# Norm row signed before it is spread, last residual added by VectorE, and a new order of work

### What does this kernel compute?

```python
q = (x @ w_q + b_q).reshape(b, t, HEADS, HEAD_DIM)
kv = (x @ w_down + b_down) @ w_up + b_up          # latent of 64
q = _rmsnorm(q, qn_w); k = _rmsnorm(k, kn_w)
q = _apply_rotary(q, emb); k = _apply_rotary(k, emb)
# selection: the 64 best causal keys of each row, from head 0, 64 dims
s = jnp.where(tri, -jnp.inf, jnp.einsum('bhqd,bhkd->bhqk', qs, ks) / math.sqrt(SEL_DIM))
idx = jax.lax.top_k(s, SEL_TOPK)[1]
...
scores = jnp.tanh(q @ k.T / math.sqrt(HEAD_DIM) / SOFTCAP) * SOFTCAP
attn = jax.nn.softmax(scores + alibi + amask)
y = attn @ v
gate = jax.nn.sigmoid(y @ gate_w + gate_b)
x = _layernorm(x + (y * gate) @ w_o + b_o)
x = _layernorm(x + gelu(x @ w1q.T + b1) @ w2q.T + b2)   # ternary w1q, w2q
```

### What was edited?

The norm weight row is spread over the partitions for the rotation tables. Before, TensorE did this in five products, two of them with a row of minus ones. Now VectorE multiplies the row's first partner halves by -1 in place (`sign_norm_row`) and one product spreads it. The second residual, x1, was added into the accumulating banks by two products with the identity; now VectorE adds it in PSUM after the layer bias (`second_residual`), and `second_layer` waits for that. The banks 5 and 7 are exchanged between the hidden pieces and the second accumulator. The first query head is loaded and projected before the latent. All five lists (SyncE's loads, TensorE, ScalarE, VectorE, GpSimd) have a new order; the diff shows the parts of TensorE's and VectorE's that matter most.

```diff
-        H_BANKS = (2, 3, 6, 5)
-        f_ps = (ps[:, 4, 0:DIM], ps[:, 7, 0:DIM])
+        H_BANKS = (2, 3, 6, 7)
+        f_ps = (ps[:, 4, 0:DIM], ps[:, 5, 0:DIM])
...
-            x_half(1)
+            first_up_weights()
+            queries()
             row_trig()
             x_half(0)
-            queries()
+            x_half(1)
             key_trig()
+            wq_rest(1)
+            identity()
             layer_rows()
-            first_up_weights()
-            wq_rest(1)
             up_weights()
-            identity()
             wq_rest(2)
+            wq_rest(3)
             causal()
+            wq_rest(4)
+            distance()
+            residual_rows()
+            gate_weights()
             out_weights()
-            wq_rest(3)
-            distance()
             off_diagonal()
-            wq_rest(4)
-            gate_weights()
             ffn_weights()
...
-                pe.wait_ge(norm_in, 16)
-                def own(ap):
-                    return ap.rearrange("p (w s d) -> p w s d", w=2, s=2)[:, :, 0, :]
-
-                def partner(ap, c, w):
-                    return ap.rearrange("p (w s a c i) -> p w s a c i", w=2, s=2, a=2, c=2)[:, w, 1, :, c, :]
-                mm(own(norm_ps), ones[0:1, :], own(nrow), True, True)
-                for w in range(2):
-                    for c in range(2):
-                        m = mm(partner(norm_ps, c, w), (minus_ones, ones)[c][0:1, :], partner(nrow, c, w), True, True)
-                m.then_inc(norm_spread, 1)
+                pe.wait_ge(norm_signed, 1)
+                mm(norm_ps, ones[0:1, :], nrow[:], True, True).then_inc(norm_spread, 1)
...
-                if j == 0:
-                    pe.wait_ge(yq_done, HEADS)
-                mm(f_ps[j], onesr[:], brow[:, DIM:2 * DIM], True, False)
-
-            def second_residual(j):
-                mm(f_ps[j], ident, x1[:, j, :], False, False)
+                pe.wait_ge((yq_done, yn_done)[j], HEADS)
+                mm(f_ps[j], onesr[:], brow[:, DIM:2 * DIM], True, False).then_inc(bias_spread, 1)
...
             def second_layer(g, j):
 
                 pe.wait_ge(hlo_done, g + 1)
+                if g == 0:
+                    pe.wait_ge(res_added, j + 1)
                 for part in range(2):
                     m = mm(f_ps[j], hr[:, g % HSLOTS, part, P * j:P * (j + 1)], w2q[:, g, :], False, part == 1 and g == NF - 1)
...
             warm_up(15)
             norm_rows()
+            project_first()
             latent(0)
             latent(1)
-            project_first()
             project_keys(1)
             project_keys(2)
             project(3)
...
             turn(1)
             project_keys(5)
             turn(2)
-            values_of(0)
+            project(6)
             selection_scores(0)
             selection_scores(1)
-            project(6)
+            values_of(0)
             project(7)
-            scores(0)
             values_of(1)
-            turn(3)
-            turn(4)
             project_keys(8)
             project(9)
+            turn(3)
             project(10)
-            scores(1)
+            turn(4)
+            scores(0)
             values_of(2)
+            project(12, 0)
             project_keys(11)
-            project(12, 0)
             turn(5)
             values_of(3)
...
             project(12, 1)
+            scores(1)
+            project(13)
             turn_mask(0)
             turn_mask(1)
-            project(13)
+            scores(2)
             turn(6)
+            scores(3)
             values(0)
-            scores(3)
+            turn(7)
+            values(1)
             turn_y(0)
-            values(1)
+            pair_scores(4)
...
             layer_bias(0)
             turn_x1()
             layer_bias(1)
-            second_residual(0)
-            second_residual(1)
             first_layer(0, 0)
             first_layer(1, 0)
+            first_layer(2, 0)
             first_layer(0, 1)
             first_layer(1, 1)
+            first_layer(2, 1)
             first_layer(3, 0)
-            first_layer(2, 0)
-            first_layer(2, 1)
+            first_layer(3, 1)
             first_layer(4, 0)
-            first_layer(3, 1)
             first_layer(4, 1)
             first_layer(5, 0)
+            first_layer(6, 0)
+            second_layer(0, 1)
+            second_layer(0, 0)
...
+            def sign_norm_row():
+
+                dve.wait_ge(norm_in, 16)
+                first = nrow[:].rearrange("p (w s a c i) -> p w s a c i", w=2, s=2, a=2, c=2)[:, :, 1, :, 0, :]
+                nc.vector.tensor_scalar(first, first, -1.0, None, ALU.mult).then_inc(norm_signed, 1)
...
+            def second_residual(j):
+
+                dve.wait_ge(x1_done[j], 1)
+                dve.wait_ge(bias_spread, j + 1)
+                nc.vector.tensor_tensor(f_ps[j], f_ps[j], x1[:, j, :], ALU.add).then_inc(res_added, 1)
...
+            sign_norm_row()
             row_table(0)
             row_table(1)
-            key_table(0)
-            key_table(1)
             rotated_cos(dve, nc.vector, 0)
             rotated_sin(dve, nc.vector, 0)
             rotated_sum(dve, nc.vector, 0)
+            key_table(0)
+            key_table(1)
             rotated_cos(dve, nc.vector, 1)
             rotated_sin(dve, nc.vector, 1)
+            rotated_sum(dve, nc.vector, 1)
             rotated_cos(dve, nc.vector, 2)
-            rotated_sum(dve, nc.vector, 1)
             rotated_sin(dve, nc.vector, 2)
             rotated_sum(dve, nc.vector, 2)
+            layer_bias_low()
             rotated_cos(dve, nc.vector, 3)
-            layer_bias_low()
             rotated_sin(dve, nc.vector, 3)
             rotated_cos(dve, nc.vector, 4)
             rotated_sin(dve, nc.vector, 4)
             store_selection(0)
...
-            rotated_cos(dve, nc.vector, 9)
+            unit_scaled(dve, nc.vector, 7)
             distances(0)
             distances(1)
+            rotated_cos(dve, nc.vector, 8)
             biased(0)
-            rotated_cos(dve, nc.vector, 8)
+            biased(1)
             rotated_sin(dve, nc.vector, 8)
-            biased(1)
             lower_part(5)
+            lower_part(6)
+            biased(2)
             normalise(0)
-            unit_scaled(dve, nc.vector, 7)
-            biased(2)
-            lower_part(6)
-            normalise(1)
-            rotated_sin(dve, nc.vector, 9)
             lower_part(7)
             biased(3)
...
+            ternary(7)
             statistics(0, 0)
             statistics(0, 1)
             deviation(0, 0)
             deviation(0, 1)
             normalised(0, 0)
             normalised(0, 1)
-            ternary(7)
+            second_residual(0)
+            second_residual(1)
```

More of the change, by code:

```diff
@@ L282, in layer_program @@
         norm_in = sem("norm_in")
+        norm_signed = sem("norm_signed")
         norm_spread = sem("norm_spread")
@@ L334, in layer_program @@
         out_mm = sem("out_mm")
+        bias_spread = sem("bias_spread")
+        res_added = sem("res_added")
         fabs_done = sem("fabs_done")
@@ L856, in _ @@
             turn(2)
-            values_of(0)
+            project(6)
             selection_scores(0)
             selection_scores(1)
-            project(6)
+            values_of(0)
             project(7)
-            scores(0)
             values_of(1)
-            turn(3)
-            turn(4)
             project_keys(8)
             project(9)
+            turn(3)
             project(10)
-            scores(1)
+            turn(4)
+            scores(0)
             values_of(2)
+            project(12, 0)
             project_keys(11)
-            project(12, 0)
             turn(5)
             values_of(3)
-            scores(2)
             project(12, 1)
+            scores(1)
+            project(13)
             turn_mask(0)
             turn_mask(1)
-            project(13)
+            scores(2)
             turn(6)
+            scores(3)
             values(0)
-            scores(3)
+            turn(7)
+            values(1)
             turn_y(0)
-            values(1)
+            pair_scores(4)
+            turn(8)
             gate(0)
-            turn(7)
             values(2)
             turn_y(1)
-            turn(8)
-            pair_scores(4)
+            values(3)
             gate(1)
+            pair_scores(6)
             turn(9)
-            values(3)
-            pair_scores(6)
             turn_y(2)
+            values(4)
+            gate(2)
             output(0)
+            turn_y(3)
+            turn(10)
             output(1)
-            turn(10)
-            gate(2)
-            values(4)
+            values(5)
             pair_scores(8)
-            turn_y(3)
-            values(5)
             gate(3)
             turn(11)
-            pair_scores(10)
+            values(6)
             turn_y(4)
@@ L909, in _ @@
             gate(4)
-            values(6)
-            turn(12)
```

(265 more changed lines are left out.)

24 lines of the change are left out of this document (5 added, 19 removed).

### What did one profiled run look like?

One profiled execution on the slowest core, in us unless ns is written; L12 is line 12 of the kernel. 1 busy time (PEld: TensorE's weight loads), 2 busy tenths in 40 slices (PEclk: granted clock), 3 DMA queues, 4 the chain that ended last, 5 costly groups with the idle time before them and its releaser, 6 DMA issues.

```text
span 123.8 us, 2311 instructions; the slowest of 8 cores (122.2 to 123.8 us)
## 1 busy us (share of the span) xinstructions
PE 116.9 (94%) x723; PEld 98.0 (79%) x723; DVE 93.5 (76%) x237; ACT 76.8 (62%) x230; POOL 64.1 (52%) x67
## 2 busy tenths in 40 slices
PE   6999899999999997999999999999999999999960
PEld 6994664476665596999999999998999988799950
DVE  2006697999999999889799988688758535486972
ACT  0912896499989687984787865596456332626500
POOL 8784578999958993899748044260313100030021
PEclk9999999999999999999999999999999999999999
DMA  3889998980000059800000000000000000000002
GB/s 101 180 205 249 366 367 279 310 318 40 0 0 3 0 177 283 301 9 0 0 5 0 0 3 0 5 0 0 0 0 0 5 0 0 0 0 5 3 0 85
DMA packets 3630, 10.21 MB, mean 82 GB/s; under 512 B 929, under 2 KB 1761, under 8 KB 3106
## 3 DMA queue, kind: packets, MB, share of 16 engines
q1 hardware_dynamic: 3184, 10.03, 26.4%
q10 hardware_dynamic: 434, 0.03, 0.2%
HBM read 9.79 MB, written 0.26 MB: 81 GB/s over the span
## 4 chain that ended last, share of the span: by engine, by line
PE 76%; DMA 7%; DVE 7%; SPq 3%; issue 2%; ACT 2%; POOLq 0%; POOL 0%; DVEq 0%
PE psum L573 68%; DMA x_queries_T_and_w_q<-in_x_wq 7%; PE psum L685 4%; PE psum L772 3%; DVE softcapped L1388 2%; SPq L498 1%; DVE distance L1379 1%; SPq L488 1%; DVE rotated L475 1%; ACT squares L1007 1%; DVE rotation_terms L442 1%; DVE rotation_terms L456 1%; DVE qT_hi_lo L1393 0%; DVE kT_hi_lo L1393 0%; POOLq L141 0%
## 5 line engine op out<-in xcount | busy, mean ns | idle before, releaser
L573 PE MATMUL psum<-V_and_twos,probs 128*128 128x129 f32 x192 | 24.1, 276 | 0.3 <-ACT probs L1077 0.3
L573 PEld LDWEIGHTS psum<-V_and_twos,probs 128*128 128x128 f32 x192 | 23.2, 192 | 0.9 <-ACT probs L1077 0.5
L467 POOL TENSOR_TENSOR rotated<-rotation_terms 128x512 f32<-128x512 f32 (+1 forms) x11 | 14.5, 1317 | 11.4 <-PE psum L685 5.7
L1388 DVE SCALAR_TENSOR_TENSOR softcapped<-distance,softcapped 128x640 f32<-128x640 f32 x16 | 16.3, 1036 | 0.1
L573 PE MATMUL psum<-x_queries_T_and_w_q 128*128 128x512 f32 (+2 forms) x40 | 15.8, 518 | 0.3 <-DMA x_queries_T_and_w_q<-in_x_wq 0.3
L573 PE MATMUL psum<-w_o,y_gated 128*128 128x256 f32 x64 | 15.7, 381 | 0.1
L1700 POOL TENSOR_SCALAR rope_tables<-x_queries_T_and_w_q,w_half_scale 128x512 f32<-128x512 f32 x4 | 7.3, 1824 | 15.8 <-DVE ternary_weights L1417 7.0
L1007 ACT ACTIVATE squares<-psum 128x128 bf16<-128x128 f32 x48 | 13.1, 325 | 3.0 <-PE psum L573 2.8
L1077 ACT ACTIVATE probs<-softcapped 128x640 f32<-128x640 f32 x16 | 11.8, 739 | 4.3 <-DVE softcapped L1388 4.0
L1704 POOL TENSOR_TENSOR ln_rstd<-ln_var,minus_half 128x1 f32<-128x1 f32 x4 | 2.2, 559 | 22.5 <-DVE ln_var L1459 22.5
L573 PEld LDWEIGHTS psum<-w_o,y_gated 128*128 128x128 f32 x64 | 11.6, 190 | 1.8 <-DVE y_gated L1439 0.5
(11 more groups left out here) (113 smaller groups left out, 252.5 us busy)
## 6 DMA issues: line engine op xcount, KB each, us to landing
w_o<-in_w_o SPq DMA_DIRECT2D x1, 2048.0 KB, 14.1
x_queries_T_and_w_q<-in_w SPq DMA_DIRECT2D x2, 1024.0 KB, 8.2
x_queries_T_and_w_q<-in_x_wq SPq DMA_DIRECT2D x3, 512.0 KB, 15.0
gate_w<-in_gate_w SPq DMA_DIRECT2D x1, 1024.0 KB, 17.8
x_queries_T_and_w_q<-in_x_wq SPq DMA_DIRECT2D x2, 384.0 KB, 8.2
x_keys_T_and_w_down<-in_x_down SPq DMA_DIRECT2D x2, 288.0 KB, 5.0
distance<-in_dist SPq DMA_DIRECT2D x1, 320.0 KB, 15.1
gate_w<-in_trig SPq DMA_DIRECT2D x1, 256.0 KB, 8.1
```

The source lines that it names most:

```text
L467: ops.tensor_tensor(s, rot[:, i % 2, 0, 0:HD * n], rot[:, i % 2, 1, 0:HD * n], ALU.add).then_inc(added[i], 1)
L573: return pe.matmul(o, lhsT, rhs, start=start, stop=stop, skip_group_check=True)
L1388: nc.vector.scalar_tensor_tensor(v, D[:].rearrange("p (k c) -> p k c", c=STEP), -slope(s) / SOFTCAP, v, ALU.mult, ALU.add).then_inc(biased ...
```

### How long did it take before?

| what | value |
|---|---|
| time, median of 3 runs | 125.79 us (125.64 to 125.8) |
| profiled execution: its time, its span | 125.9 us, 123.8 us |
| cores, span | 122.2 to 123.8 us |
| busy: PE, DVE, ACT, POOL | 116.9, 93.5, 76.8, 64.1 us |
| granted clock of TensorE, all cores | 0.992 to 0.999 |
| chain that ended last | PE 76%, DMA 7%, DVE 7% |
| all waits of PE | 1.2 us for the first memset, 0.7 turn(7), 0.3 weights by DMA, 0.3 values(0) |

### What happened to the run time?

Change in run time: +0.43%.

The changed kernel took 126.31 us against 125.70 us before, medians of 18 runs each. The ratio is 1.0043, with a 95% interval of 1.0031 to 1.0055: 0.4% slower. The ratio leaves out slow executions of 128 to 144 us, four of the changed kernel and one of the kernel before, which the medians include.

The account below looks back on a forecast made before the run. TensorE was taken to bound the kernel, busy for 116.9 of 123.8 us. Start, middle and tail summed as 125.79 - 0.1 + 0.1 - 0.3 = 125.5 us, range 124.6 to 126.5 us.

Parts of the forecast that it names:

- values(0) and turn(7): TensorE's waits for VectorE at these two steps, 0.27 and 0.67 us, were to shift rather than vanish.
- the term of the middle: From the selection to turn(7): later top-k and shifted stalls of 0.94 us, counted as 0.1 us lost.
- My strongest case for slower: Later top-k not made good, values(0) and turn(7) wait 0.9 us longer, additions delay the low half 0.4 us: 126.6 us.
- The selection: Before the top-k: project(6), about 2.4 us, goes ahead of the scores, values_of(0) leaves; top-k starts about 1 us later.
- The start: One norm product for five saves some 0.4 us, but a wait for projection weights follows: 0.1 us gained.
- The tail: At the first layer: three instead of two high halves fit before the low half, which comes no sooner: 0.3 us gained.

### Why was the prediction wrong?

I forecast 125.5 us with 124.6 to 126.5 us as range, faster at 0.47 and slower at 0.35. The time, 126.31 us, lies in the range, but on the other side: 0.4% slower, where I had 0.2 to 0.3 us gained. That the range holds it is luck. I had the slower half of the range for longer waits at values(0) and turn(7), which fell, and for an addition in the tail, which delays nothing.

**The main cause.** Queries and keys are rotated in 14 units out of cosine and sine terms; for most units GpSimd does the sum of the two, the scaling by the norm and the root that this scaling needs. The new order put GpSimd's roots of units 11 to 13 ahead of its sum of unit 9. Its sum and scaling of unit 10 (53.86 and 55.22 us) then ran beside VectorE's gating of head 0 and biases of heads 4 and 5. These read both inputs from SBUF and stretched from 0.42 to 0.59 us and from 1.55 to 2.39 us. The probabilities of head 4 were late, and TensorE, which sets the time, stood for 0.67 us at values(4), the product of head 4's probabilities with the values; start to start that is 0.83 us. In the kernel before, the roots stood at this place, and a gating beside them, which reads both its inputs from SBUF, kept its 0.41 us; the timeline of its core 1:

```profile
52.78 2.52 POOL L1687 TENSOR_TENSOR rstd<-mean_squares,minus_half 128x12 f32<-128x12 f32 x1
...
53.78 0.41 DVE L1439 SCALAR_TENSOR_TENSOR y_gated<-gate_tanh,y_T 128x256 f32<-128x256 f32 x1
```

With that one step of GpSimd's list back in its old place, and everything else as changed, the wait went and the median was 125.55 us, 0.2 us under before; the changed kernel was 0.61 us over it.

Stretched biases as such were not the loss. The 16 biases took 16.3 us in the kernel before and 13.6 us in the changed one, and the fastest kernel of all, 124.76 us, has 16.3 us too. The new order stretches fewer of them. What it cost was the place: the two came just ahead of values(4), where TensorE had no slack left.

The Trainium skill, "SBUF — State Buffer", section "Who interferes with whom", says that a VectorE instruction with two SBUF inputs contends with a GpSimd instruction that reads SBUF, and that the later one is blocked until the other ends, while one with at most one SBUF input is not, unless it runs in a mode that uses both ports. By that rule, the trace agrees for the sums and scalings: the sine half started at 52.53 us beside GpSimd's scaling of 52.40 to 53.51 us and ended 0.28 us after it; the first bias started 0.13 us behind the start of the scaling of 55.22 to 56.32 us, took 1.66 us and ended at 57.01, 0.69 us after it, close to its whole time of 0.8 us; and VectorE's operations on PSUM beside the sum of 53.86 us kept their length. For the roots the trace does not agree. They read SBUF too, yet beside a root of 2.28 us, in the run with the roots moved back, VectorE's gating and its two biases kept their 0.42 and 1.55 us. The measurement decides: here the sums and scalings blocked VectorE and the roots did not.

**The step that failed.** It is the term of the middle, 0.1 us lost, where the runs show about 1.5 us. I took TensorE's list of waits before, 0.94 us at values(0) and turn(7), as all that the new order could give or take in the middle of the kernel, and looked no further than turn(7). The 10 us behind turn(7) had no wait before, and I did not ask there which order of three engines had kept it so. GpSimd does not appear in my sum at all. With the start and the tail of the change on the kernel before, and the old middle, it took 124.76 us: the middle's new order costs about 1.5 us by the medians, and 1.37 us in the traces between project(3), the projection of unit 3, and the first layer bias. Of these 1.37 us the one step of GpSimd's list is worth 0.95 us.

**values(0) and turn(7).** I wrote that TensorE's waits at these two steps, 0.27 and 0.67 us before, shift rather than vanish. They did: 0.17 and 0.32 us, and 0.44 us new at turn(6), 0.93 us in sum. My strongest case for slower had them 0.9 us longer. With VectorE's scaling of unit 7 moved behind the distances the wait at turn(6) went to scores(3) and values(0), and the kernel took 126.42 us, no less than as changed.

**The selection.** I said that the top-k starts about 1 us later, since project(6) stands ahead of the selection scores. From project(3) on core 1 its first step came 7.27 us in, before 6.84 us: 0.4 us later. In the kernel with the start and the tail of the change and the old middle it came at 6.27 us, so the middle's order does delay it by the 1.0 us that I said, and the start's new order had paid 0.6 us of it. project(6) itself takes 2.0 us start to start, where I had put 2.4 us. Yet the selection ended 0.5 us earlier than before (25.58 against 26.08 us), since another collision went away. Before, the comparison behind the top-k stood beside GpSimd's sum of unit 7, here in the timeline of core 1 of the kernel before:

```profile
36.32 1.27 POOL L467 TENSOR_TENSOR rotated<-rotation_terms 128x512 f32<-128x512 f32 x1 [1.31 <-PE psum L685]
36.63 1.45 DVE L1360 TENSOR_SCALAR not_selected<-sel_work 128x256 bf16<-128x256 f32 x2
```

In the changed kernel the same step took 0.62 us:

```profile
37.83 0.62 DVE L1354 TENSOR_SCALAR not_selected<-sel_work 128x256 bf16<-128x256 f32 x2
```

That gain was not used: VectorE then stood idle 1.25 us, and the masks were turned no sooner.

**The start.** I counted 0.1 us gained, on the ground that it ends in a wait for the projection weights. Added to the tail, the start of the change brought 0.5 us (125.27 to 124.76 us), and in the traces from project(3) to the first layer bias 0.54 us (96.09 to 95.55 us on core 1), 0.45 us of it a wait that is gone. I had read the slowest core alone, where that wait of 0.33 us for a DMA hid the one behind it. On the seven other cores turn(0), the transposition of the first query head, waited 0.24 to 0.45 us for that head; here core 1 of the kernel before:

```profile
14.74 0.44 PE L685 MATMUL psum<-constants,rotated 128*128 128x128 f32 x2 [0.45 <-ACT rotated L1032]
```

With that head first, the wait is gone from all eight cores, and a new one stands ahead of it, since nothing lies between the latent and the keys any more; core 1 of the changed kernel:

```profile
12.57 1.13 PE L575 MATMUL psum<-w_up_and_bias,latent_T_and_ones 65*128 65x128 f32 x8 [0.71 <-ACT latent_T_and_ones L1120]
```

The masks are turned 26.6 us after project(3) in the changed kernel and 26.5 us before, though the changed one has project(13), 2.0 us, done by then and not scores(2), 1.1 us.

**The tail.** I forecast 0.3 us gained, as three high halves instead of two fit in front of the low half. This held: with the tail of the change alone the kernel took 125.27 against 125.62 us. My strongest case for slower blamed the tail's additions for 0.4 us; the low half starts 1.46 us after the layer bias, before 1.50 us, so they delay nothing. The new product of the norm row, at the start, takes 0.96 us start to start where five took 1.46 us; I had 0.4 us saved and it is 0.5 us.

**What stays open.** With the collision undone the kernel takes 125.55 us, with the whole old middle 124.76 us. The two were measured beside different runs of the kernel before (125.76 and 125.62 us), and in the traces from project(3) to the first layer bias the difference is only 0.4 us (95.96 against 95.55 us, core 1). TensorE's listed waits do not explain it, for they sum to 0.93 us at turn(6), values(0) and turn(7) in the one and to 0.94 us at values(0) and turn(7) in the other. About 0.17 us lies at gate(15): output(12) no longer stands between gate(14) and turn_y(15), so ScalarE copies for turn_y(15) only behind the tanh of gate(14), and output(13) takes 1.03 us until gate(15) instead of 0.86 us. The rest was not taken apart.

### What carries over to other kernels?

When a change reorders several engines' lists, the waits of the bottleneck before tell only what can be gained. What can be lost lies where it did not wait, and is found by asking, for each of its steps, what stood between the producer and the consumer and whether it still does. Lay VectorE's operations with two SBUF inputs beside GpSimd's sums and scalings, and keep the pair apart where the bottleneck has little slack, for the fastest kernel here has more stretched biases than the changed one; one step of GpSimd's list was worth more here than the tail and its new residual together. Read the waits of all cores: the slowest one's own wait may hide the one that the others share.

### What did the runs show of the hardware that I had not expected?

- A collision costs VectorE nearly all of GpSimd's operation: half of the sine terms took 1.26 to 1.31 us beside sums and scalings of 1.1 to 1.3 us, and 0.4 us alone.
- GpSimd's roots are not of this kind. In the run with the roots moved back, one of 2.28 us (53.91 to 56.19 us) lay beside the gating and all but the last 0.4 us of the two biases, and these kept 0.42 and 1.55 us.
- VectorE's comparison on one SBUF input also stretched beside a GpSimd sum, 1.45 against 0.62 us for two.
- The one wait of TensorE that was compared so costs more than the list shows: 0.67 us in the list was 0.83 us from start to start. Where nothing waits, the same turn_y(2) of 0.38 us has its next product begin 0.22 us after it.
